# Third stage of a graph layer: gated chunks spread among the kept ones, three groups turned, copied and summed as one

**Trace summary.** The page is one execution under the profiler, slowest core; times in us unless marked ns, Lnnn a source line. Parts: engine busy times, 40 slices in busy tenths (PEclk is TensorE's granted clock), DMA queues, the critical chain, the costliest instruction groups (busy, mean ns, idle before and its releaser), DMA issues. The chain is left out here.

```text
span 2488.6 us, 21449 instructions
## 1 busy us (share of the span) xinstructions
PE 904.2 (36%) x5706; PEld 454.9 (18%) x5706; DVE 1052.7 (42%) x1751; ACT 564.6 (23%) x554; POOL 1742.9 (70%) x1672
## 2 busy tenths in 40 slices
PE   4423232322223222322233222322233200877776
PEld 3111010100011001100010001100011000766662
DVE  4423322332223322322223222322224498988897
ACT  1100000000000000000000000000000396999975
POOL 7777777777777777777777777777777411866653
PEclk8655555555555555555555555555555555999898
DMA  9755455455555555555555555678655498977732
GB/s 269 188 122 122 125 128 124 122 129 133 123 123 122 124 130 123 122 128 134 123 123 122 123 130 123 173 199 214 174 123 122 148 383 317 330 270 255 254 102 104
DMA packets 247380, 404.59 MB, mean 163 GB/s; under 512 B 66782, under 2 KB 132124, under 8 KB 234736
## 3 DMA queue, kind: packets, MB, share of 16 engines
q1 hardware_dynamic: 141417, 290.49, 39.5%
q0 software_dynamic: 50048, 51.30, 11.6%
q10 hardware_dynamic: 55819, 61.63, 8.3%
HBM read 295.52 MB, written 107.76 MB: 162 GB/s over the span
## 5 line engine op out<-in xcount | busy, mean ns | idle before, releaser
L394 POOL DMA_INDIRECT rows<-p_table,idx x1500 | 1417.9, 945 | 457.3 <-issue 447.0
L488 PE MATMUL xg_ps<-ident,rows 128*128 128x128 f32 x564 | 156.2, 432 | 1077.9 <-DMA rows<-p_table,idx 1077.9
L546 ACT ACTIVATE z_sb<-z_ps 128x512 f32<-128x512 f32 x196 | 116.8, 596 | 1781.1 <-PE z_ps L441 1757.3
L711 DVE TENSOR_TENSOR z_sb<-z_sb,xg_ps 128x512 f32<-128x512 f32 x144 | 99.0, 688 | 758.4 <-PE xg_ps L488 758.4
L441 PE MATMUL z_ps<-into_z,with_w 128*64 128x512 f32 (+1 forms) x784 | 382.1, 1074 | 20.5 <-DMA with_w<-q_table 15.2
L488 PEld LDWEIGHTS xg_ps<-ident,rows 128*128 128x128 f32 x564 | 100.2, 215 | 1313.4 <-DMA rows<-p_table,idx 1313.4
L1003 POOL TENSOR_TENSOR h_buf<-h_buf,s_all 128x1536 f32<-128x1536 f32 x66 | 224.3, 3424 | 83.3 <-ACT h_buf L971 83.0
L680 DVE TENSOR_TENSOR into_z<-d_in,node_ps 84x1024 f32<-84x1024 f32 x196 | 235.1, 1200 | 25.9 <-DMA d_in<-dst_f 25.8
L606 DVE COPY idx<-src_idx 128x16 int32 (+1 forms) x93 | 19.4, 210 | 518.3 <-PE xg_ps L488 278.0
L1014 PE MATMUL sum_ps<-near,h_rows 128*64 128x84 f32 x3128 | 147.7, 246 | 39.8 <-DVE agg L1067 31.0
L713 DVE BATCH_NORM_STATS2 stats<-z_sb 128x512 f32 (+1 forms) x196 | 135.6, 692 | 32.5 <-DVEq L708 5.3
(11 more groups left out here) (156 smaller groups left out, 771.9 us busy)
## 6 DMA issues: line engine op xcount, KB each, us to landing
s_all<-edge_mem SPq DMA_DIRECT2D x102, 768.0 KB, 7.0
d_in<-dst_f SPq DMA_DIRECT2D x97, 672.0 KB
edge_mem<-z_sb ACTq DMA_DIRECT2D x97, 512.0 KB, 4.7
into_z<-e_main SPq DMA_DIRECT2D x98, 336.0 KB
near<-near_mem SPq DMA_DIRECT2D x65, 504.0 KB, 4.8
near_mem<-near_one SPq DMA_DIRECT2D x97, 336.0 KB, 4.4
rows<-p_table,idx POOLq DMA_INDIRECT x1500
agg<-edge_mem SPq DMA_DIRECT2D x8, 768.0 KB
```

What stands on the lines that cost most here:

```text
L394: gp.indirect_dma_start(out=to[0:size.tile, t, h, :], out_offset=None, in_=table, in_offset=bass.IndirectOffsetOnAxis(ap=which, axis=0)).t ...
L488: mm = pe.transpose(xg_ps[s][:, t * size.tile:(t + 1) * size.tile], edges(t), eye)
L546: act.activation(z_sb[s][:, 0:size.half], z_ps[s % 2][:, 0:size.half], ACT.Copy).then_inc(e_copied, 1)
L711: v.tensor_tensor(z, z, xg_ps[s][:, part], ALU.add).then_inc(z_copied, 1)
```

**Starting point.**

| what | value |
|---|---|
| time, median of 3 runs | 2487.29 us (2486.99 to 2487.63) |
| the profiled execution: its own time; its span | 2490.44 us; 2488.6 us |
| busy in the span: PE, DVE, ACT, POOL | 904.2, 1052.7, 564.6, 1742.9 us |
| first Exp of the third stage starts | 2105.27 us |
| first transpose; first copy of turned rows | 2112.02; 2113.17 us |
| last add to `agg` starts; the last stage's first matmul | 2427.1; 2430.1 us |
| transposes (L1025) in all; sums (L1014) in all | 108.3 us, x782; 147.7 us, x3128 |
| copies of turned rows on ScalarE (L982) | 16.6 us, x28, 592 ns each |
| one load of ScalarE's function table | 1.28 us |
| copies of `base_s` at the end of the second stage (L870, L871) | 0.54 and 0.15 us |
| a 128x512 copy on VectorE (L1075); chunk tensor multiply on GpSimd (L1003) | 690 ns; 3470 ns |

**Reference program.**

```python
def _bn(x, gamma, beta):
    m = x.mean(axis=0)
    v = x.var(axis=0)
    return gamma * (x - m) * jax.lax.rsqrt(v + EPS) + beta
total_edge = jnp.concatenate([node_feats[src], node_feats[dst], edge_feats], axis=-1)
nbr_filter = jax.nn.sigmoid(_bn(total_edge @ W1.T + b1, g1, bt1))
nbr_core = jax.nn.softplus(_bn(nbr_filter, g2, bt2))
h = nbr_filter * nbr_core
agg = jax.ops.segment_sum(h, dst, num_segments=N_NODES)
new_node = _bn(agg, g3, bt3)
return node_feats + new_node
# then: layernorm(x + the layer's result)
```

**Patch.** The chunks whose gates are kept are no longer 0 to 27 but 0 to 11, 18 to 23, 36 to 41 and 54 to 57; the others are gated in runs of six (the last run is chunks 64 and 65), each ahead of its first chunk. ScalarE's loop is written out, and it copies no turned rows. TensorE turns the three groups of a chunk into one three-bank buffer of two, and VectorE copies it in one instruction of 128x1536. The sums of the three groups lie side by side in one bank. VectorE's order for chunk t is: the adds of chunk t-2, the compare of chunk t, the copy of chunk t. The second stage's main loop is written out too, and the copies of `base_s` go to GpSimd at its start.

```diff
 
-        EARLY, MORE = 8, 8
+        READY_RUNS, GATE_RUNS = (range(18, 24), range(36, 42), range(54, 58)), (
+            range(12, 18), range(24, 30), range(30, 36), range(42, 48), range(48, 54), range(58, 64), range(64, CHUNKS + 1))
+        READY = [c for run in READY_RUNS for c in run]
+        GATED = [c for run in GATE_RUNS for c in run]
+        EARLY = 8
+        MORE = len(READY) - EARLY
         early = [agg[:, n * CHUNK * HALF:(n + 1) * CHUNK * HALF].rearrange("p (k w) -> p k w", k=CHUNK) for n in range(EARLY)]
...
 
-                    c = C_SLOTS + n + (MORE if n >= EARLY else 0)
+                    c = READY[n] if n < EARLY else GATED[n - EARLY]
                     last = ((c + 1) * CHUNK - 1) // 2
                     for s in range(2):
...
             def in_order(eng, body):
 
 
-                rounds(eng, MAIN_CHUNKS, S, lambda n, s, turn: body(n, n + S + FIRST, s, turn))
+                for n in range(MAIN_CHUNKS):
+                    body(n, GATED[n], n % S, n // S)
                 for n in range(MAIN_CHUNKS, MAIN_CHUNKS + S):
                     body(n, n % S, n % S, n // S)
 
...
                 def chunk_pair(n):
-                    return edge_mem[(S + EARLY + 2 * n) * CHUNK:(S + EARLY + 2 * n + 2) * CHUNK].rearrange("k p w -> p k w")
+                    c = READY[EARLY + 2 * n]
+                    return edge_mem[c * CHUNK:(c + 2) * CHUNK].rearrange("k p w -> p k w")
...
             def _(gp):
                 gp.memset(ones_col[:], 1.0).then_inc(ones_set, 1)
+                gp.tensor_copy(base_c[:, 0:CHUNKS, 0:2 * CHUNK], base_s[:, 0:2 * GROUPS].rearrange("a (c j) -> a c j", c=CHUNKS))
+                gp.tensor_copy(base_c[:, CHUNKS, 0:2], base_s[:, 2 * GROUPS:])
                 gp.wait_ge(s_counted, EARLY)
...
                 v.tensor_copy(flag3[:], high_count[:])
 
-                v.tensor_copy(base_c[:, 0:CHUNKS, 0:2 * CHUNK], base_s[:, 0:2 * GROUPS].rearrange("a (c j) -> a c j", c=CHUNKS))
...
 
-            H, BATCH, KEPT = 6, 6, C_SLOTS + EARLY + MORE
+            H = 6
             h_buf = [sb(f"h_buf{s}", [P, CHUNK, HALF]) for s in range(H)]
...
             near_loaded = [sem(f"near_loaded{s}") for s in range(2)]
             win_start = sb("win_start", [P, WINDOWS])
             win_rel = sb("win_rel", [P, 2 * TILES])
-            turn_ps = [stage.enter_context(nc.psum_tensor(f"turn_ps{s}", [P, TILES, P], F32)) for s in range(4)]
-            sum_ps = [stage.enter_context(nc.psum_tensor(f"sum_ps{s}", [P, 512], F32)) for s in range(CHUNK)]
-            iota_ps = stage.enter_context(nc.psum_tensor("iota_ps", [P, 512], F32))
+            turn_ps = [stage.enter_context(nc.psum_tensor(f"turn_ps{s}", [P, CHUNK, TILES, P], F32)) for s in range(2)]
+            sum_ps = stage.enter_context(nc.psum_tensor("sum_ps", [P, 512], F32))
+            iota_bank = stage.enter_context(nc.psum_tensor("iota_ps", [P, 512], F32))
+            iota_ps = iota_bank[:, 0:WIN]
...
-            def turn_of(m, k):
-                return turn_ps[(m.slot * CHUNK + k) % 4]
-
-            def helped(c):
-
-                return isinstance(c, int) and c < KEPT
-
-            def wait_rows(eng, c, k):
-
-                if helped(c):
-                    if k == 1:
-                        after(eng, rows_by_act, c + 1)
-                    else:
-                        after(eng, rows_ready, 2 * c + 1 + k // 2)
-                else:
-                    eng.wait_ge(rows_ready, c * CHUNK - KEPT + k + 1)
+            def sum_of(k, h):
+                return sum_ps[h * F:(h + 1) * F, k * WIN:(k + 1) * WIN]
 
...
             def ready(m):
 
-                return isinstance(m.c, int) and m.c < KEPT
+                return m.c < S or m.c in READY
 
             blk = stage.enter_context(nc.Block())
+
...
+                def raise_chunk(m, general):
+                    if not ready(m):
+                        act.wait_ge(gated, GATED.index(m.c) + 1)
+                    elif not here(m):
+                        act.wait_ge(z_loaded[m.slot], 16 * m.turn + 16 * loads_so_far[m.slot])
+                    after(act, h_turned, (m.c - H + 1) * CHUNK)
+                    act.activation(m.cols(h_buf[m.slot % H]), m.cols(s_in[m.slot]), ACT.Exp, scale=bn2[:, 0:1], bias=bn2[:, 1:2]).then_inc(raised, 1)
+                    if general:
+                        after(act, maxed, m.c)
+                        act.activation(m.cols(lin), m.cols(s_in[m.slot]), ACT.Identity,
+                                       scale=bn2[:, 0:1], bias=bn2[:, 1:2]).then_inc(lined, 1)
+
+                def log_chunk(m, general):
+                    act.wait_ge(capped if general else raised, m.c + 1)
+                    act.activation(m.cols(h_buf[m.slot % H]), m.cols(h_buf[m.slot % H]), ACT.Ln, bias=1.0).then_inc(logged, 1)
+
+                def all_chunks(general):
+                    for c in range(CHUNKS + 1):
+                        if c > 0:
+                            log_chunk(item(c - 1), general)
+                        for run in GATE_RUNS:
+                            if c == run[0]:
+                                act.preload_act_table_set("sigmoid_and_others")
+                                for one in run:
+                                    gate(item(one))
+                                act.preload_act_table_set("natural_log_exp_and_others")
+                        raise_chunk(item(c), general)
+                    log_chunk(item(CHUNKS), general)
+
+                rare = act.value_load(flag3[:], min_val=0, max_val=1)
+                with act.If(rare < 1):
+                    all_chunks(False)
+                with act.Else():
+                    all_chunks(True)
...
                     for t in range(n.tiles):
                         for h in range(2):
-                            mm = pe.matmul(sum_ps[k][h * F:(h + 1) * F, 0:WIN], h_rows[m.slot % 2][0:n.tile, k, t, h * F:(h + 1) * F],
+                            mm = pe.matmul(sum_of(k, h), h_rows[m.slot % 2][0:n.tile, k, t, h * F:(h + 1) * F],
                                            hots[0:n.tile, h * n.tiles + t, :], start=(t == 0), stop=(t == n.tiles - 1))
                     return mm
 
...
                 def step(back, general):
                     if m := back(2):
                         pe.wait_ge(h_ready, m.c + 1)
+                        after(pe, rows_ready, m.c - 1)
                         for k in range(m.groups):
-                            if not isinstance(m.c, int) or m.c * CHUNK + k >= 4:
-                                wait_rows(pe, m.c - 2 if k == 0 else m.c - 1, (k + 2) % CHUNK)
                             for t in range(m.size.tiles):
-                                mm = pe.transpose(turn_of(m, k)[0:m.size.tile, t, :], h_buf[m.slot % H][:, k, t * m.size.tile:(t + 1) * m.size.tile], ident[:])
+                                mm = pe.transpose(turn_ps[m.slot % 2][0:m.size.tile, k, t, :], h_buf[m.slot % H][:, k, t * m.size.tile:(t + 1) * m.size.tile], ident[:])
                             mm.then_inc(h_turned, 1)
                     if m := back(3):
                         if not general:
                             pe.wait_ge(near_ready, m.c + 1)
                             if m.size is FULL:
                                 pe.wait_ge(near_loaded[m.slot % 2], 16 * (m.turn * (S // 2) + m.slot // 2 + 1))
+                        pe.wait_ge(rows_ready, m.c + 1)
                         for k in range(m.groups):
                             g = m.c * CHUNK + k
-                            wait_rows(pe, m.c, k)
                             if not general:
-                                after(pe, win_added, g - CHUNK + 1)
...
-                def add(m, k, h, base):
+                def add(k, h, base):
                     lanes = agg[h * F:(h + 1) * F, bass.ds(base, WIN)]
-                    return v.tensor_tensor(lanes, lanes, sum_ps[k][h * F:(h + 1) * F, 0:WIN], ALU.add)
-
-                def copy_group(m, k):
-                    if m and k < m.groups and not (helped(m.c) and k == 1):
-                        g = m.c * CHUNK + k
-                        v.wait_ge(h_turned, g + 1)
-                        after(v, summed, g - 2 * CHUNK + 1)
-                        at = (slice(0, m.size.tile), slice(0, m.size.tiles))
-                        v.tensor_copy(h_rows[m.slot % 2][:, k][at], turn_of(m, k)[at]).then_inc(rows_ready, 1)
+                    return v.tensor_tensor(lanes, lanes, sum_of(k, h), ALU.add)
 
                 def copy_rows(m):
-                    for k in range(CHUNK):
-                        copy_group(m, k)
-
-                def add_group(m, k, bases):
-                    if m and k < m.groups:
-                        g = m.c * CHUNK + k
-                        v.wait_ge(summed, g + 1)
-                        after(v, win_added, g)
-                        add(m, k, 0, bases[2 * k])
-                        add(m, k, 1, bases[2 * k + 1]).then_inc(win_added, 1)
```

(86 more changed lines are left out.)

**Estimate beforehand.** VectorE was taken to bound the third stage: 287 us of work at 97% is 296 us, plus 3 us for gate runs, 299 instead of 318. 2487.3 - 19 - 0.7 gives about 2468 us, between 2456 and 2479.

**Outcome.** Slower: a run takes 0.83% more time than it did.

| | median | runs |
|---|---|---|
| before | 2486.85 us (2485.91 to 2487.63) | 8 |
| changed | 2507.64 us (2506.33 to 2508.88) | 8 |
| ratio | 1.0083, 95% interval 1.0072 to 1.0094 | |

The changed kernel is 20.8 us slower. Its profiled execution took 2510.6 us (span 2508.8 us). The time sits in the third stage: from its first transpose (2109.93 us) to the last stage's first matmul (2449.02 us) it takes 339.1 us, where the kernel before took 318.1 us. It begins 2.1 us earlier, and the last stage takes 59.8 us instead of 58.5 us: 21.0 - 2.1 + 1.3 gives the 20.2 us between the spans.

A forecast was written before the change was run, and what follows sets the result against it.

The forecast's parts named there:

- with fewer handoffs I take 97%: Third stage, VectorE: busy 97% of the time, 95% in a stretch before, so 287 us of work take 296 us.
- The busy time of a chunk on VectorE: Third stage: six adds 1.43, compare 1.21 and copy 1.77 us make 4.41 us a chunk, 287 us over 65 chunks.
- gate runs that follow each other: Third stage: buffers worth 26 us cover TensorE's 19 us wait with little to spare where two runs meet; 3 us allowed.
- Spreading the gated chunks: Third stage: evens out VectorE and ScalarE, each having slack where the other is the limit; ScalarE then needs about 286 us.
- The one-piece copy: Third stage, VectorE: one copy of a chunk's turned rows takes 1.77 us, extended at 1.05 ns a column.
- The strongest way to the other side: Third stage: VectorE waits for TensorE 0.6 us twice a chunk, 5.1 us a chunk, 331 us, 2500 us; chance of slower 0.07.
- The second stage's end: End of the second stage: it loses 0.7 us of copies.

The follow-up runs named there:

- both repairs: The changed kernel with the base load moved behind the compare and each half's add waiting only for the same half's earlier add: 2465.50 us, ratio 0.9913.

**Why the prediction was wrong.**

The forecast was 2468 us (2456 to 2479), from a third stage of 299 us instead of 318; measured were 2507.64 us and a stage of 339.1 us. The direction was wrong as well.

**The main cause.** In each chunk VectorE reads six window bases into registers, a load of 0.81 us in its own queue. The change put it between the last adds and the compare. Only the last 0.3 us of the adds ran over it, so the compare waited 0.51 us for the load in each of 65 chunks. With the load alone moved behind the compare the kernel took 2475.1 us, 32.5 us less, and 65 x 0.51 is 33 us. So placed, the change is a gain, 0.9952 of the time before (0.9936 to 0.9969). The Trainium skill, in "Advanced Engine Details and Errata", section "Sequencer Loop", says that other engine instructions can be read and queued while a control instruction executes. In the trace the last add, which stood ahead of the load in the queue, started under it (at 2185.36 us), but the compare behind it did not: it started 0.05 us after the load's end.

**The step that failed: "with fewer handoffs I take 97%".** The busy time of a chunk on VectorE was right: forecast 4.41 us (adds 1.43, compare 1.21, copy 1.77), measured 1.43, 1.21 and 1.75. What stood between the instructions was put down to handoffs with other engines and taken from an occupancy (95% in a stretch before the change, put at 97% after it). It fell to 83% in the stretches looked at. The gaps were VectorE's own: 0.51 us from the load, and 0.32 us in the adds, less some 0.16 us by which compare, copy and adds overlap at their ends. 5.05 us a chunk instead of 4.55 is 33 us of the 40 us by which the stage missed.

**The adds in a row.** Before, a copy or a compare stood between the adds of two groups, and hid the wait for the group before and the making of the next address (the register operation of 0.053 us). In a row nothing hides them: six adds of 0.239 us took 1.75 us. With a separate wait for each half they took 1.58 us, and the kernel took 2493.6 us, 14.1 us less, with the load unmoved.

**Filling and draining the stage.** Beside the cadence the forecast had 3 us, for gate runs that follow each other, and nothing for filling and draining. The gate runs cost TensorE 0.6 us. But 8.2 us pass in the changed kernel from the first transpose (2109.93 us) to the first add (2118.09 us), and 3.5 us from the start of the last two adds (2445.49 us) to the last stage's first matmul. These 11.7 us (10 us in the kernel before) are, within 2 us, the rest of the 40. With both repairs the cadence of 4.41 us was better than the 4.55 us forecast, the stage took 295.9 us and the kernel 2465.5 us, inside the range given for the change itself.

**Spreading the gated chunks: the mechanism was right.** Six buffers did cover the gate runs: behind the first transpose, TensorE's waits for GpSimd fell from 16.9 us (25.8 less the first, of 8.9) to 0.6 us. The row of the kernel before is:

```profile
PE turn_ps L1025 <- POOL h_buf L1003: 25.8, 7, 8.9
```

With the spread, the order of copies, adds and load as before, and every copy on VectorE, the kernel took 2482.3 us, 4.3 us less than before. The gain is small because VectorE then needs 4.73 us in every chunk, where ScalarE's help had made it 4.14 us in the kept ones (compares at 2162.29 and 2166.43 us); 65 x 4.73 is already 307 of the 318 us.

**The one-piece copy.** Forecast 1.77 us, measured 1.75 us, against 2.07 us for three of 0.69 us. The regrouping as a whole is a gain once the load is out of the way: 2475.1 us with it and the load moved, against 2482.3 us with the spread and three pieces. The one-piece copy by itself was not run.

**The strongest way to the other side, TensorE and its single bank of sums.** The forecast named two waits of 0.6 us in each chunk, 5.1 us a chunk and 2500 us. Its 5.1 us comes out only on TensorE's 3.94 us; on VectorE's 4.41 us two such waits would make 5.6 us. The chunk of 5.05 us and the time came out near that, but for another reason. VectorE waited 3.5 us in all for TensorE's sums. TensorE's 106.4 us of waits for the adds are the largest of the profile, and they fell to 76.8 us when only the load was moved. With two banks of sums a chunk took 5.17 us where GpSimd was idle, with one bank 5.18 us (both with the comparison row in SBUF). That VectorE alone binds is shown; that one bank would also do at a pace much under 4.41 us is not.

**The second stage's end.** 0.7 us were forecast for the copies of `base_s` that left VectorE, and the profiled executions agree: from the end of the first stage (its norm's aggregate starts at 1968.08 us before and 1966.64 us after) to the first transpose it is 143.9 and 143.3 us. The first transpose came 2.1 us earlier because the first stage, which the change leaves alone, ended 1.4 us earlier in that execution; in six other kernels with the same first two stages, one profiled execution each, the first transpose came between 2106.3 and 2108.2 us.

**What to carry to other kernels.**

An occupancy of 95% is not a property of the engine but of the order of its instructions: before regrouping, list what the sequencer does between them (register loads, address arithmetic, waits on its own semaphores), and ask which long instruction hides each after the change. Put a register load right behind the issue of an instruction at least as long as the load (here a compare of 1.21 us over a load of 0.81 us), not behind short ones. A large wait of a neighbour (here 106 us of TensorE) can be a mere symptom where the engine it waits for hardly waits itself; the "issue" time ahead of one instruction, 65 times 0.5 us, was the row to read.

**What the runs showed of the hardware beside that.**

A VectorE compare of 128x1008 with one input in PSUM took 1.21 us whatever GpSimd did. With both inputs in SBUF it took 1.21 us while GpSimd was idle, and up to 4.5 us when it started while GpSimd multiplied from SBUF (the mean of all 65 was 2.06 us with one bank of sums, 2.57 us with two); this alone made the changed kernel 62.8 us slower. The Trainium skill, in "SBUF — State Buffer", section "Who interferes with whom", says that a VectorE instruction with two SBUF inputs contends with a GpSimd instruction that reads SBUF, and that one with at most one SBUF input, outside the two-port modes, does not. The runs agree: up to 4.5 us against 1.21 us. The copy of the comparison row to PSUM, which the kernel has from before, is worth these 62.8 us.

TensorE's granted clock was 1.00 (its level of 2.4 GHz) in each stretch from 2120 to 2400 us of the changed kernel, in which TensorE never paused longer than 2.0 us. In the kernel before it was 0.86 on average in the stretch from 2350 to 2400 us, partly at the level of 1.2 GHz; there TensorE paused twice behind gate runs, 3.0 and 3.1 us, and the twelve transposes right behind each pause took 2.82 us, where twelve others took 1.53 us. What that clock is worth here no run tested; VectorE, not TensorE, set the pace of the changed kernel.
